# A cross-attention and FFN kernel on eight cores: the projection's centring work is put behind the first score products

## The chip, the cores and the metric

One Trainium2 chip, eight cores. Every core runs the same program on its own two batches of 128 rows; the weights are repeated. The time is the device time of the slowest core, in microseconds (us). Three runs of the kernel before give a median of 52.93 us (52.89 to 53.55).

## The reference

Two batches per core, each with 128 rows of 256 values in `x` and 128 rows of 64 in `ctx_512`.

```
n  = layernorm(x)                       # 256 wide: 16 heads of 16, 4 groups of 4 heads
p  = softmax(n_head @ ctx_group.T / 4)  # keys and values are both ctx_512, one group for 4 heads
x1 = x + (p @ ctx) @ Wc.T + bc
t  = layernorm(x1)
r  = top 4 of softmax(t @ w_router), renormalised, times expert_scale
mix = amplitudes squared, normalised over 8 bases; weights of the 8 bases = sum over the 4 experts
z  = sum over k of weight_k * silu(t @ w_gate_k) * (t @ w_up_k)      # 8 bases of 128
out = x1 + z @ w_down + (silu(t @ shared_gate) * (t @ shared_up)) @ shared_down
```

## The kernel before, in words

Everything is written out by hand: each engine has one list of calls, and semaphores join them. Products that need more than the rounded type holds are made from a high part and a remainder (`hi`, `lo`); of the FFN's weights each piece of 512 columns is rounded (`weight_hi`, on ScalarE L576 or on GpSimd L364), and its remainder is taken by GpSimd in two halves (`weight_lo`, L370) or by VectorE (L1085).

**Attention.** For each batch n, VectorE takes row statistics (`stats_of`, L1042) and centres the rows (`center`, L1054), GpSimd raises the variance to -1/2 (`rsqrt`, L334), VectorE writes the high part of q (`q_hi`, L1061) and its remainder (`q_lo`, L1067; L1074 for the first half of batch 0), and a third copy of q is written by ScalarE for batch 0 and by GpSimd for batch 1 (`q_again`, L499 and L359). TensorE transposes the parts of k (`transpose_k`, L718; its remainder comes from GpSimd, `k_lo`, L338) and of q (`transpose_q`, L730; half h is 0 or 1), and ScalarE or VectorE copies them out of PSUM (L511, L516, L1080). `max_scores(n, v)` (L743) forms the score products of unit v only to find the row maxima, which VectorE takes (`maxima`, L1093) and writes into q. `transpose_q_max` (L757) transposes q with its maxima, ScalarE copies it out (L526, L521), and `scores` (L772) gives the shifted scores, of which ScalarE takes exponentials (L537, L532). `values` (L791) multiplies them with the values.

**The projection.** The columns' mean of `Wc` over its rows is taken off, so that the projected rows have mean zero. `mean_projection` (L701) multiplies a matrix of 1/256 with `wc_sb` on TensorE, `evacuate_wbar` (L480) copies the mean out on ScalarE, `center_projection` (L352) subtracts it on GpSimd, `transpose_projection` (L709) transposes the four blocks on TensorE, and `evacuate_wcT` (L486) copies them out on ScalarE. The result is needed by `values(0, 1)`, which uses the same PSUM bank, and by `project` (L822).

**The start.** TensorE opens with 18 products of constants (`keep_warm`, L694). All loads are issued by SyncE's queue, in program order: batch 0's rows, `ctx_512`, `Wc`, batch 1's rows, the bias, four pieces of gate and up weights, the router's weights, the shared weights and the rest.

**ScalarE around the second batch's scores.** Its list reads, from the exponentials of (1, 0) on: `exps(1, 0)`, `split_router_hi` (L562, waits for the router's weights), `weight_hi(2)` (L576), `evacuate_q_max(1, 1)` (L521). TensorE's `scores(1, 2)` waits for the last of them.

Of the kernel before, what the change touches and what calls it, by code (L numbers as in the profile page):

```python
# [44 lines left out]
def build(nc, x, ctx_in, wc, bc, w_router, w_gate, w_up, w_down, amplitudes, expert_scale,  # L45
# [20 lines left out]
    with ExitStack() as stack:  # L66
# [50 lines left out]
        rows = sb("rows", [P, B, D])  # L117
# [76 lines left out]
        x_loaded, ctx_loaded, wc_loaded, bias_loaded = sems("x_loaded"), sem("ctx_loaded"), sem("wc_loaded"), sem("bias_loaded")  # L194
# [104 lines left out]
        @block.sync  # L299
        def _(sp):  # L300
            sp.dma_start(rows[:, 0, :], x[0]).then_inc(x_loaded[0], 16)
            sp.dma_start(ctx_sb[:, :, :], ctx_in.rearrange("b t d -> t b d")).then_inc(ctx_loaded, 16)
            sp.dma_start(wc_sb[:, :, :], wc.rearrange("(m p) d -> p m d", p=P)).then_inc(wc_loaded, 16)
            sp.dma_start(rows[:, 1, :], x[1]).then_inc(x_loaded[1], 16)
            sp.dma_start(bias_bc[:, :], bc.partition_broadcast(P)).then_inc(bias_loaded, 16)
            for i, (src, half) in enumerate(((w_gate, 0), (w_up, 0), (w_gate, 1), (w_up, 1))):
                sp.dma_start(piece(w_all, i), src.rearrange("(c p) n -> p c n", p=P)[:, :, half * W:(half + 1) * W]
                             ).then_inc(w_loaded[i], 16)
            sp.dma_start(router_sb[:, :, :], w_router.rearrange("(c p) n -> p c n", p=P)).then_inc(router_loaded, 16)
            sp.dma_start(w_all[:, :, SH:SH + SI], shared_gate.rearrange("(c p) n -> p c n", p=P)).then_inc(w_loaded[4], 16)  # L310
            sp.dma_start(w_all[:, :, SH + SI:SH + 2 * SI], shared_up.rearrange("(c p) n -> p c n", p=P)
                         ).then_inc(w_loaded[4], 16)
            sp.dma_start(amp[:, :, :], amplitudes).then_inc(amp_loaded, 16)
            sp.dma_start(escale[:, :], expert_scale.rearrange("(e a) -> e a", a=1)).then_inc(amp_loaded, 16)
            sp.dma_start(down_sb[:, 0, :], w_down).then_inc(down_loaded, 16)
            sp.dma_start(down_sb[:, 1:3, :], shared_down.rearrange("(c p) n -> p c n", p=P)).then_inc(down_loaded, 16)
            for n in range(B):
                sp.wait_ge(out_done, n + 1)
                sp.dma_start(out[n], out_sb[n][:, :]).then_inc(out_stored[n], 16)
            for n in range(B):  # L320
                sp.wait_ge(out_stored[n], 16)

        @block.gpsimd
        def _(pool):
# [6 lines left out]
            def rsqrt(n):  # L331

                pool.wait_ge(var_done, n + 1)
                nc.gpsimd.tensor_tensor(rstd[n][:, :], var_eps[n][:, :], neg_half[:, 0:1], ALU.pow).then_inc(rstd_done, 1)  # L334
# [6 lines left out]
            def copy_values(n):  # L341
                pool.wait_ge(consts_made, CONSTS)
                pool.wait_ge(ctx_loaded, 16)
                nc.gpsimd.tensor_copy(v_ones[n][:, :, 0:DH], ctx_sb[:, n, :].rearrange("t (g d) -> t g d", d=DH)
                                      ).then_inc(v_done[n], 1)

            def center_projection():

                pool.wait_ge(wc_loaded, 16)
                pool.wait_ge(wbar_done, 1)  # L350
                for m in range(KC):
                    nc.gpsimd.tensor_tensor(wc_c[:, m, :].rearrange("p (h g r) -> p h g r", h=HALVES, g=GROUPS),  # L352
                                            by_half(wc_sb[:, m, :]),
                                            wbar[:, :].rearrange("p (h g r) -> p h g r", h=HALVES, g=GROUPS),
                                            ALU.subtract).then_inc(wc_c_done, 1)
# [81 lines left out]
            k_lo(1)  # L437
            copy_values(1)
            copy_values(0)
            center_projection()  # L440
            rsqrt(1)
            q_again(0)
            q_again(1)
            center_bias()
# [27 lines left out]
        def _(act):  # L472
# [4 lines left out]
            def evacuate_wbar():  # L477

                act.wait_ge(wbar_ps, 1)
                nc.scalar.activation(wbar[:, :].rearrange("p (h g r) -> p h g r", h=HALVES, g=GROUPS),  # L480
                                     by_half(ps_w[:, 0:D]), ACT.Copy).then_inc(wbar_done, 1)

            def evacuate_wcT():

                act.wait_ge(wcT_ps, 1)
                nc.scalar.activation(wcT_c[:, :, :].rearrange("p c n -> p (c n)"), ps_w[:, :], ACT.Copy  # L486
                                     ).then_inc(wcT_done, 1)
# [26 lines left out]
            def evacuate_qT(n, p):  # L514
                act.wait_ge(qT_ps[n], p + 1)
                nc.scalar.activation(qT[n][:, p, :, :].rearrange("r j s -> r (j s)"), ps_q[p][:, :],  # L516
                                     ACT.Copy).then_inc(qT_done[p][n], 2)
# [6 lines left out]
            def evacuate_q_max_first(half):  # L524
                act.wait_ge(q_max_ps[0], 1)
                nc.scalar.activation(q_maxT[0][:, 0, 2 * half:2 * half + 2, :].rearrange("r j s -> r (j s)"),  # L526
                                     ps_qmax[:, 2 * S * half:2 * S * (half + 1)], ACT.Copy).then_inc(q_max_done[0], 1)
# [7 lines left out]
            def exps_first(a):  # L535
                act.wait_ge(score_ps[0], 1)
                nc.scalar.activation(probs[0][0][:, 2 * a:2 * a + 2, :].rearrange("t x s -> t (x s)"),  # L537
                                     ps_score[0][:, 2 * S * a:2 * S * (a + 1)], ACT.Exp,
                                     scale=SCORE_SCALE).then_inc(probs_done[0], 1)
# [14 lines left out]
            def mean_of_bias():  # L554

                act.wait_ge(bias_loaded, 16)
                nc.scalar.activation(bias_share[:, :], bias_bc[:, :], ACT.Copy, scale=1.0 / D,
                                     accum_out=bias_mean[:, 0:1]).then_inc(bias_mean_done, 1)
# [68 lines left out]
            normalize_first()  # L627
            q_again(0)
            q_again(1)
            evacuate_wbar()  # L630
            evacuate_kT(0)
            evacuate_kT(1)
            evacuate_qT(0, 1)
            mean_of_bias()
            evacuate_wcT()
            evacuate_q_max_first(0)
            evacuate_q_max_first(1)
            evacuate_qT(1, 0)
            exps_first(0)
            exps_first(1)  # L640
            exps(0, 1)
            evacuate_q_max(0, 1)
            evacuate_qT(1, 1)
# [46 lines left out]
        def _(pe):  # L690
# [256 lines left out]

            keep_warm(18, bank[3])
            pe.wait_ge(const_made, 1)
            mean_projection()  # L950
            transpose_k(0)
            transpose_q(0, 0)
            transpose_q(0, 1)
            transpose_k(1)
            max_scores(0, 0)
            max_scores(0, 1)
            transpose_projection()
            transpose_q_max(0, 0)
            max_scores(0, 2)
            transpose_q(1, 0)  # L960
            max_scores(0, 3)
            scores(0, 0)
            scores(0, 1)
            max_scores(1, 0)
# [422 lines left out]
```

## Time and profile before

| | us |
|---|---|
| median of three runs | 52.93 (52.89 to 53.55) |
| the profiled execution | 52.83 |
| longest span in it, core 5 | 50.6 |
| shortest span in it, core 3 | 48.9 |

The span runs from a core's first instruction to its last; the 2.2 us between span and time lie around it. On the slowest core TensorE (PE) is busy for 43.0 us, the load of its weights (PEld) for 34.1, VectorE (DVE) for 32.2, GpSimd (POOL) for 31.5 and ScalarE (ACT) for 29.0. Those are means over stages with different limits: between 10 and 16 us DVE is hardly ever idle, between 16 and 25 us ACT is the fullest, and from 24 us on PE is. Spans differ from core to core by 1.7 us, though all run one program, so cores are compared with each other below.

### The profile page before, as it was taken

The numbers are of one execution on the slowest core, as the hardware profiler recorded it, in microseconds if no ns is written. First come the engines' busy times: TensorE is split into PE (matmuls) and PEld (weight loads), VectorE is DVE, ScalarE is ACT, GpSimd is POOL, SyncE is SP. The second block draws the span as 40 slices with busy tenths as digits, with TensorE's granted clock in tenths as the row PEclk, the third lists the DMA queues.
The fourth block names the chain that finished last, engine by engine and source line by source line (L and its number), as shares of the span: only waits on it lengthen the run. The fifth ranks groups of instructions, "written<-read, shape, count | busy, mean of one in ns | idle before, by whom it ended". The sixth has DMA issues, their size and how long they took to land.

```text
span 50.5 us, 992 instructions; the slowest of 8 cores (48.9 to 50.6 us)
## 1 busy us (share of the span) xinstructions
PE 43.1 (85%) x281; PEld 34.3 (68%) x281; DVE 32.3 (64%) x124; ACT 28.9 (57%) x68; POOL 31.6 (62%) x43
## 2 busy tenths in 40 slices
PE   3997199986997999179999999999999999899800
PEld 3773188955874959077588896898868888699500
DVE  2986540699899294500868975790999995963020
ACT  4802803497795989999989667393226503760200
POOL 3204700953799999999992999996000599886000
PEclk9999999999999999999999999999999999999999
DMA  0436589979997992000000000000000000000302
GB/s 0 130 88 178 144 177 185 105 144 230 387 372 197 356 317 77 0 0 0 6 0 0 0 0 0 0 0 13 0 0 0 0 0 0 0 0 0 104 13 91
DMA packets 3876, 4.19 MB, mean 83 GB/s; under 512 B 800, under 2 KB 2848, under 8 KB 3872
## 3 DMA queue, kind: packets, MB, share of 16 engines
q1 hardware_dynamic: 3872, 4.14, 30.8%
q8 instruction: 2, 0.03, 0.2%
q14 instruction: 2, 0.02, 0.1%
HBM read 3.88 MB, written 0.26 MB: 82 GB/s over the span
## 4 chain that ended last, share of the span: by engine, by line
PE 74%; DVE 8%; issue 7%; ACT 5%; ACTq 0%
PE bank L864 26%; PE bank L694 8%; PE bank L791 4%; PE bank L701 4%; PE bank L772 4%; PE bank L822 4%; PE bank L743 3%; PE bank L730 3%; PE bank L940 3%; PE bank L844 2%; DVE q_parts L1093 2%; PE bank L945 2%; PE bank L832 1%; DVE qT L1080 1%; PE bank L799 1%
## 5 line engine op out<-in xcount | busy, mean ns | idle before, releaser
L370 POOL TENSOR_TENSOR w_lo<-w_all,w_hi 128x512 fp32r<-128x512 f32 x8 | 11.4, 1439 | 0.2
L864 PE MATMUL bank<-w_hi,yT_hi 128*128 128x512 f32 (+1 forms) x22 | 9.1, 414 | 0.0
L864 PE MATMUL bank<-w_lo,yT_hi 128*128 128x512 f32 (+1 forms) x22 | 8.2, 374 | 0.0
L864 PE MATMUL bank<-w_hi,yT_lo 128*128 128x512 f32 (+1 forms) x22 | 8.2, 374 | 0.0
L1093 DVE TENSOR_REDUCE q_parts<-bank 128x4 fp32r<-128x512 f32 x8 | 5.3, 683 | 1.1 <-PE bank L743 1.1
L1205 DVE SCALAR_TENSOR_TENSOR bases<-bank,coeff,gated 128x128 f32<-128x128 f32 x16 | 4.7, 341 | 0.6 <-PE bank L864 0.5
L864 PEld LDWEIGHTS bank<-w_hi,yT_lo 128*128 128x128 f32 x22 | 4.1, 188 | 0.8
L694 PE MATMUL bank<-const-bfloat16-1.0 128*128 128x256 bf16 x18 | 4.0, 418 | 0.8 <-PEq L1374 0.8
L772 PE MATMUL bank<-q_maxT,kT 128*128 128x256 f32 x16 | 3.4, 312 | 1.4 <-ACT q_maxT L521 1.4
L864 PEld LDWEIGHTS bank<-w_hi,yT_hi 128*128 128x128 f32 x22 | 4.2, 191 | 0.5
L864 PEld LDWEIGHTS bank<-w_lo,yT_hi 128*128 128x128 f32 x22 | 4.2, 189 | 0.5
L418 POOL TENSOR_TENSOR sum<-bases 128x512 f32<-128x512 f32 x1 | 1.3, 1299 | 4.9 <-DVE bases L1205 4.9
L532 ACT ACTIVATE probs<-bank 128x512 f32<-128x512 f32 x7 | 4.1, 599 | 0.2
L772 PEld LDWEIGHTS bank<-q_maxT,kT 128*128 128x128 f32 x16 | 2.3, 190 | 2.4 <-ACT q_maxT L521 2.0
L606 ACT ACTIVATE tanh_g<-bank,rstd 128x512 f32<-128x512 f32 x4 | 2.8, 688 | 1.9 <-PE bank L864 1.8
L364 POOL TENSOR_TENSOR w_hi<-w_all,const-float32-1.0 128x1024 fp32r<-128x1024 f32 x2 | 3.8, 1898 | 0.0
L694 PEld LDWEIGHTS bank<-const-bfloat16-1.0 128*128 128x128 bf16 x18 | 2.6, 147 | 1.7 <-issue 0.7
L743 PE MATMUL bank<-kT,qT 128*128 128x256 f32 x16 | 3.6, 313 | 0.0
L701 PE MATMUL bank<-wc_sb,average 128*128 128x256 f32 x4 | 2.0, 667 | 1.4 <-issue 1.4
L576 ACT ACTIVATE w_hi<-w_all 128x1024 fp32r<-128x1024 f32 x3 | 3.1, 1050 | 0.0
L352 POOL TENSOR_TENSOR wc_c<-wc_sb,wbar 128x256 f32<-128x256 f32 x2 | 1.4, 735 | 2.4 <-ACT wbar L480 2.4
L334 POOL TENSOR_TENSOR rstd<-var_eps,neg_half 128x1 f32<-128x1 f32 x2 | 1.2, 582 | 2.7 <-DVE var_eps L1050 2.7
(147 smaller groups left out, 112.6 us busy)
## 6 DMA issues: line engine op xcount, KB each, us to landing
w_all<-in_L_ffn_w_gate SPq DMA_DIRECT2D x2, 512.0 KB, 9.3
w_all<-in_L_ffn_w_up SPq DMA_DIRECT2D x2, 512.0 KB, 10.9
rows<-in_x SPq DMA_DIRECT2D x2, 128.0 KB, 3.4
wc_sb<-in_L_xattn_Wc SPq DMA_DIRECT2D x1, 256.0 KB, 4.4
w_all<-in_L_ffn_shared_w_gate SPq DMA_DIRECT2D x1, 256.0 KB, 9.6
w_all<-in_L_ffn_shared_w_up SPq DMA_DIRECT2D x1, 256.0 KB, 9.6
down_sb<-in_L_ffn_shared_w_down SPq DMA_DIRECT2D x1, 256.0 KB, 7.7
out<-out_sb SPq DMA_DIRECT2D x2, 128.0 KB, 1.7
```

Source lines behind the costliest of these rows:

```text
L364: nc.gpsimd.tensor_tensor(piece(w_hi, i), piece(w_all, i), nc.const_aps.tensor(1.0, [P, KC, W], F32), ALU.mult).then_inc(w_hi_done[i], 1)
L370: nc.gpsimd.tensor_tensor(piece(w_lo, i)[:, c, :], piece(w_all, i)[:, c, :], f32(piece(w_hi, i)[:, c, :]), ALU.subtract).then_inc(w_lo_don ...
L532: nc.scalar.activation(probs[n][v][:, :, :].rearrange("t x s -> t (x s)"), ps_score[v % 2][:, :], ACT.Exp, scale=SCORE_SCALE).then_inc(pro ...
L576: nc.scalar.activation(piece(w_hi, i), piece(w_all, i), ACT.Copy).then_inc(w_hi_done[i], 1)
L606: nc.scalar.activation(tanh_g[half][n][:, :], ffn_bank(n, "gate", half)[:, :], ACT.Tanh, scale=rstd2[n][:, 1:2]).then_inc(tanh_done[n], 1)
L694: nc.tensor.matmul(dst[:, 0:W // 2], ones[:, 0:P], ones[:, 0:W // 2], start=True, stop=True)
L701: t = nc.tensor.matmul(ps_w[:, 0:D], average[:, :], wc_sb[:, m, :], start=(m == 0), stop=(m == KC - 1))
L743: t = nc.tensor.matmul(ps_max[p][:, 2 * T * j:2 * T * (j + 1)], qT[n][:, h, 2 * p + j, :], kT[:, n, p, :, :].rearrange("r a t -> r (a t)") ...
L772: t = nc.tensor.matmul(ps_score[p][:, 2 * S * a:2 * S * (a + 1)], kT[:, n, p, a, :], q_maxT[n][:, h, 2 * p:2 * p + 2, :].rearrange("r j s ...
L864: t = nc.tensor.matmul(ffn_bank(n, what, half)[:, 0:width], l[n][:, c, :], r[:, c, col:col + width], start=(c == 0 and i == 0), stop=(c == ...
L1093: nc.vector.tensor_reduce(places[:, p, :, :, 3 * DH], ps_max[p][:, :].rearrange("s (j a t) -> s j a t", a=2, t=T), AX.X, ALU.max).then_inc ...
L1205: nc.vector.scalar_tensor_tensor(out=bases[n][:, k, :], in0=src, scalar=coeff[n][:, k:k + 1], in1=gated[half][n][:, i * I:(i + 1) * I], op ...
```

## The change

Nothing is added or removed. Five moves are made:

- the load of batch 1's rows is issued before the load of `Wc`, not behind it;
- on TensorE `mean_projection` goes from ahead of all transposes to behind `max_scores(0, 1)`, and `transpose_projection` from there to behind `max_scores(0, 3)`;
- on ScalarE `evacuate_wbar`, `mean_of_bias` and `evacuate_wcT` go behind the copies and exponentials that the diff shows;
- on GpSimd `rsqrt(1)` goes ahead of `center_projection`.

```diff
@@ SyncE
+            sp.dma_start(rows[:, 1, :], x[1]).then_inc(x_loaded[1], 16)
             sp.dma_start(wc_sb[:, :, :], wc.rearrange("(m p) d -> p m d", p=P)).then_inc(wc_loaded, 16)
-            sp.dma_start(rows[:, 1, :], x[1]).then_inc(x_loaded[1], 16)
@@ GpSimd
+            rsqrt(1)
             center_projection()
-            rsqrt(1)
@@ ScalarE
-            evacuate_wbar()
             evacuate_kT(0)
             evacuate_kT(1)
             evacuate_qT(0, 1)
-            mean_of_bias()
-            evacuate_wcT()
+            evacuate_wbar()
             evacuate_q_max_first(0)
             evacuate_q_max_first(1)
+            mean_of_bias()
             evacuate_qT(1, 0)
             exps_first(0)
             exps_first(1)
+            evacuate_wcT()
             exps(0, 1)
@@ TensorE
-            mean_projection()
             transpose_k(0)
             transpose_q(0, 0)
             transpose_q(0, 1)
             transpose_k(1)
             max_scores(0, 0)
             max_scores(0, 1)
-            transpose_projection()
+            mean_projection()
             transpose_q_max(0, 0)
             max_scores(0, 2)
             transpose_q(1, 0)
             max_scores(0, 3)
+            transpose_projection()
             scores(0, 0)
             scores(0, 1)
```

The compiled order on TensorE, from the constants' products on (L701 is the mean, L709 its transposes; L718 and L730 transpose k and q, L743 are the score products for the maxima, L757 transposes q with maxima, L772 are the shifted scores):

```order
 L694 MATMUL bank<-const-bfloat16-1.0 128x256 x18
-L701 MATMUL bank<-wc_sb,average 128x256 x2
 L718 MATMUL bank<-ident_r,k_parts 128x128 x4
 L730 MATMUL bank<-ident_r,q_parts 128x128 x8
 L718 MATMUL bank<-ident_r,k_parts 128x128 x4
 L743 MATMUL bank<-kT,qT 128x256 x4
-L709 MATMUL bank<-ident_f,wc_c 128x128 x4
+L701 MATMUL bank<-wc_sb,average 128x256 x2
 L757 MATMUL bank<-ident_r,q_parts 128x128 x4
 L743 MATMUL bank<-kT,qT 128x256 x2
 L730 MATMUL bank<-ident_r,q_parts 128x128 x4
 L743 MATMUL bank<-kT,qT 128x256 x2
+L709 MATMUL bank<-ident_f,wc_c 128x128 x4
```

The first transposes stand directly behind the constants' products now, and the second batch's first q transposes (the L730 in the lower half) stand between the mean and its own transposes.

GpSimd at the same place (L334 is the power -1/2 of batch 1, L352 the centring of the projection, L359 the third copies of batch 1's q, which the L730 of batch 1 wait for):

```order
 L344 COPY v_ones<-ctx_sb 128x4x16 [waits ctx_loaded,consts_made] x2
+L334 TENSOR_TENSOR rstd<-var_eps,neg_half 128x1 [waits var_done]
 L352 TENSOR_TENSOR wc_c<-wc_sb,wbar 128x256 [waits wbar_done,wc_loaded]
 L352 TENSOR_TENSOR wc_c<-wc_sb,wbar 128x256
-L334 TENSOR_TENSOR rstd<-var_eps,neg_half 128x1 [waits var_done]
 L359 TENSOR_TENSOR q_parts<-q_parts,const-float32-1.0 128x4x2x16 [waits q_hi_done1] x2
```

The centring, which waits for the mean from TensorE by way of ScalarE, still stands ahead of the q copies L359.

## Rows read from the trace of the kernel before

**Rows 1.** Spans and mean granted TensorE clock by core.
```profile
core 4: 50.4 us, clock 1.000
core 5: 50.6 us, clock 0.994
```
**Rows 2.** Chain of waits, core 5: start us, length us, what.
```profile
0.78 4.00 PE bank L694 x18
...
5.98 2.04 PE bank L701 x4
...
21.61 0.51 PE bank L772 x2
```
**Rows 3.** Timeline of PE, core 5: start, length, engine, line, operation, idle before.
```profile
9.61 0.87 PE L743 MATMUL bank<-kT,qT 128*128 128x256 f32 x4
10.32 0.60 PE L709 MATMUL bank<-ident_f,wc_c 128*128 128x128 f32 x4
...
12.48 0.50 PE L730 MATMUL bank<-ident_r,q_parts 128*128 128x128 f32 x4 [0.16 <-DVE q_parts L1067]
...
14.44 0.47 PE L743 MATMUL bank<-kT,qT 128*128 128x256 f32 x2
15.31 0.50 PE L730 MATMUL bank<-ident_r,q_parts 128*128 128x128 f32 x4 [0.40 <-issue]
```
**Rows 4.** Timeline of PE, core 1.
```profile
5.95 1.10 PE L701 MATMUL bank<-wc_sb,average 128*128 128x256 f32 x4 [1.18 <-issue]
...
7.18 0.85 PE L730 MATMUL bank<-ident_r,q_parts 128*128 128x128 f32 x8
...
11.50 0.50 PE L730 MATMUL bank<-ident_r,q_parts 128*128 128x128 f32 x4 [0.15 <-DVE q_parts L1067]
```
**Rows 5.** Timeline of DVE, core 5.
```profile
4.99 0.32 DVE L1074 TENSOR_TENSOR q_parts<-normed,q_parts 128x128 fp32r<-128x128 f32 x1
...
6.76 0.43 DVE L1042 BATCH_NORM_STATS2 stats<-rows 128x6 f32<-128x256 f32 x1 [1.06 <-DMA rows<-in_x]
9.04 0.42 DVE L1080 CAST qT<-bank 128x256 fp32r<-128x256 f32 x1 [1.85 <-PE bank L730]
...
10.16 1.27 DVE L1093 TENSOR_REDUCE q_parts<-bank 128x4 fp32r<-128x512 f32 x2
...
11.66 0.72 DVE L1067 SCALAR_TENSOR_TENSOR q_parts<-xc,rstd,q_parts 128x64 fp32r<-128x64 f32 x2
...
13.93 1.28 DVE L1067 SCALAR_TENSOR_TENSOR q_parts<-xc,rstd,q_parts 128x64 fp32r<-128x64 f32 x2
```
**Rows 6.** Timeline of DVE, core 1.
```profile
7.72 0.42 DVE L1080 CAST qT<-bank 128x256 fp32r<-128x256 f32 x1 [0.52 <-PE bank L730]
```
**Rows 7.** Timeline of POOL, core 5.
```profile
4.39 0.59 POOL L338 TENSOR_TENSOR k_parts<-ctx_sb,k_parts 128x64 fp32r<-128x64 f32 x2
...
8.60 1.43 POOL L352 TENSOR_TENSOR wc_c<-wc_sb,wbar 128x256 f32<-128x256 f32 x2 [3.19 <-ACT wbar L480]
...
11.70 0.40 POOL L359 TENSOR_TENSOR q_parts<-q_parts,const-float32-1.0 128x128 fp32r<-128x128 f32 x1 [0.83 <-DVE q_parts L1061]
```
**Rows 8.** Timeline of ACT, core 5.
```profile
8.06 0.39 ACT L480 ACTIVATE wbar<-bank 128x256 f32<-128x256 f32 x1 [2.63 <-PE bank L701]
...
11.11 0.60 ACT L486 ACTIVATE wcT_c<-bank 128x512 f32<-128x512 f32 x1
...
15.91 0.60 ACT L516 ACTIVATE qT<-bank 128x512 fp32r<-128x512 f32 x1 [0.61 <-PE bank L730]
...
19.72 0.41 ACT L562 ACTIVATE router_hi<-router_sb 128x256 fp32r<-128x256 f32 x1
```
**Rows 9.** Timeline of ACT, core 4.
```profile
19.56 0.42 ACT L562 ACTIVATE router_hi<-router_sb 128x256 fp32r<-128x256 f32 x1 [0.74 <-DMA router_sb<-in_L_ffn_w_router]
```
**Rows 10.** SyncE's queue, core 5: the issue; then, by transfer, KB and us to landing.
```profile
7.33 0.95 SPq L309 DMA_DIRECT2D router_sb<-in_L_ffn_w_router  x1
...
router_sb<-in_L_ffn_w_router SPq DMA_DIRECT2D x1, 128.0 KB, 10.8
```

## The prediction, made before the changed kernel ran

> **What bounds the kernel now.** I read the spans of all cores first, because the time is the slowest core's. Core 5 has 50.6 us and core 4 has 50.4 [rows 1]; cores 0 and 2 read 50.5 and 50.2 in the same view, and the other four 48.9 to 49.5. One program, so something early differs between cores. The chain of waits on core 5 says where it runs: through 18 products of constants until 4.78, an idle stretch, the mean of the projection at 5.98 for 2.04 us, and later the scores that begin at 21.61 [rows 2]. The timelines of PE on two cores give the first difference: the mean takes 2.04 us on core 5 and 1.10 on core 1 [rows 2, 4]. The granted clock of both stretches reads 1.00, but the same instructions need almost twice the time, so I take core 5 (and 0 and 2, where the mean takes 2.05 and 2.04) to have been at 1.2 GHz there and core 1 at 2.4, after the same idle stretch behind the constants' products. That costs core 5 some 1.0 us: its second q transposes begin at 12.48, core 1's at 11.50 [rows 3, 4]. The timeline of ACT on core 4 gives the second difference. Core 4 was at 2.4 GHz, and yet it is slow, since ACT waits 0.74 us for the router's weights and splits them only at 19.56 [rows 9]; core 5 does so at 19.72 with no wait [rows 8]. Behind the router ACT has one rounding and then the copy that PE's scores at 21.61 wait for [rows 2]. From there on PE is nearly full, and the order is fixed, so the start of `router_hi` carries the end: 19.72 goes with a span of 50.6 and 19.56 with 50.4, a distance of 30.9 in both.
>
> So the sum has one target: when does ACT reach the router's weights, and are they there?
>
> **Step 1, the head.** The mean is taken out from in front of the transposes. The first k remainder is ready at 4.39 plus half of 0.59, 4.7 [rows 7], and PE is free at 4.78 [rows 2]; the k transposes start at 4.8 and not behind the mean. The q transposes need the remainder that ends at 4.99 + 0.32 = 5.31 [rows 5]. At 2.4 GHz DVE's first copy of qT starts 7.72 - 7.18 = 0.54 us behind their start [rows 4, 6]: 5.85. In DVE's list the statistics of batch 1 stand before it. They started at 6.76 when their rows landed [rows 5]. In the load's new, third place lay `Wc`, which PE began to use at 5.98 [rows 2] and which is twice as large, so 6.0 is the late end for the rows; then 0.43 of statistics [rows 5] gives 6.4. Early end 6.1, and I take 6.3 for the qT copy, against 9.04 on core 5 and 7.72 on core 1.
>
> **Step 2, maxima and mean.** Maxima start 10.16 - 9.04 = 1.12 behind the qT copy and take 1.27 for two [rows 5]: 7.4 to 8.7. PE's score products start 9.61 - 9.04 = 0.57 behind it, 6.87, and hand over 10.32 - 9.61 = 0.71 later [rows 3]: the mean starts at 7.58. Its weights are in the place that batch 1's rows had, landed 6.76 [rows 5], so the load is hidden by 0.8 us; without that cover each us later than 7.6 is a us lost. At 1.10 us [rows 4] the mean ends at 8.68. PE has nothing else to do then, for the next transposes wait for the maxima until 8.7: the mean itself is paid by that gap.
>
> **Step 3, what comes late next.** The mean's copy on ACT starts 0.04 behind it (5.98 + 2.04 against 8.06), the centring on POOL 0.54 after that [rows 2, 7, 8], at 9.26, and takes 1.43 [rows 7]: 10.69. In POOL's queue the third copy of batch 1's q stands behind it: 0.40 more [rows 7], 11.09. Before, DVE released the second q transposes. By DVE alone they could now start 12.48 - 10.16 = 2.32 behind the maxima, 9.7, or 10.3 if the remainders of q stretch from 0.72 to the 1.28 us that the later pair shows beside a busy POOL [rows 5]. POOL gives 11.1, and that counts. Core 5 gains 12.48 - 11.1 = 1.4, core 1 only 0.4. About 1 us of the earlier start is thus handed back to the centring, which was harmless while it ran ahead of everything.
>
> **Step 4, to the third q transposes.** On core 5 PE works from 12.48 to 14.44 + 0.47 = 14.91, 2.43 us, and then waits for DVE until 15.31 [rows 3]. Now the four transposes of the projection lie inside: 0.60 by their row [rows 3], about 0.5 since the last overlaps its follower. 11.1 + 2.43 + 0.5 = 14.0. DVE's last remainder began 13.93 - 12.48 = 1.45 behind the transposes and took 1.28 [rows 5]: 11.1 + 2.73 = 13.8, not later. So 14.0 against 15.31.
>
> **Step 5, ACT.** From those transposes to the router's split it is 19.72 - 15.31 = 4.41 [rows 3, 8]. The copy of the transposed projection, 0.60, now lies between exponentials; ACT's idle 0.61 before its qT copy takes part of it [rows 8]. Bounds 0 and 0.60, taken 0.3, as the idle time shrinks when PE comes earlier. ACT arrives at 14.0 + 4.4 + 0.3 = 18.7. The mean of the bias moves within idle time and costs nothing; its users on POOL come later. POOL's long list of remainders starts earlier with it.
>
> **Step 6, are the weights there?** The router's load is the tenth, behind the same bytes as before. On core 5 it landed at 7.33 + 10.8 = 18.1 [rows 10], on core 4 at 19.56 [rows 9]; computed likewise, cores 0, 2 and 7 have 18.1, 18.8 and 18.5, cores 1, 3 and 6 15.4, 17.8 and 15.8. The change does not touch it. So core 4 in this execution would split at 19.56 again and keep its 50.4, while core 5 would come down by 1.0, to 49.6. The sum against the profiled execution's 52.83: between -0.2 (this execution's loads) and -1.0 (all loads there by 18.7). The latest load of eight cores differs from run to run; I take 19.3, between this one's latest two (18.8 and 19.56) and nearer the latter, since the latest counts: 19.3 + 30.9 = 50.2, so 52.4 us. The profiled time is 0.1 below the median shown; I leave that in the range.
>
> **Rivals.** *A, the router's load decides* (my forecast, **0.50**): 52.4, within 52.0 and 52.9. *B, the loads are early*: every core gets step 5's arrival, 49.6 + 2.2 = 51.8, and down to 51.3 if the qT copy and ACT come at the early ends. For it: five of the eight landings lie at 18.1 or below. Against it: one in eight suffices to spoil it. **0.20**. *C, the gain is eaten on the core*: a core is still at 1.2 GHz when the moved mean runs, which costs 2.04 - 1.10 = 0.94 [rows 2, 4] on the path through POOL, or the late `Wc` costs as much; ACT arrives at 19.7 or a little later, 52.8 to 53.3. For it: three of eight cores were low until about 9 us. Against it: the idle 1.2 us ahead of the mean shrinks to nothing, and the cores at 2.4 GHz differ in nothing else that the trace shows. **0.20**. *D, slower*: one core's clock stays low beyond some 9.5 us, so that the score products and transposes at 10 to 14 us run at half speed as well. The price: 0.94 for the mean, 0.5 for the k and q transposes, 0.4 for the score products [rows 3], and about 0.9 on step 4's 2.4 us of PE work: 18.7 + 2.7 = 21.4, 1.7 behind core 5's 19.72, 54.5 us; 54.0 where it lasts half as long. It decides from one core out of eight. For it: behind the constants' products PE now has 16 transposes and the waits between them where the long products of the mean stood. Against it: cores 0, 2 and 5 rose to 2.4 GHz within just such q transposes, at about 9.1 us, with no idle time ahead, though the mean stood before those. **0.10**.
>
> The Trainium skill, page "TensorE: Matmul & The Clock Gate", section "Part 4: PE-mode transpose", says that transposes do not count as busy time for the clock gate as other products do. By that rule the moved mean takes away what brings the clock up, and D's 54.0 to 54.5 would be the result. The three cores' rise during q transposes speaks only weakly against it, for the mean was ahead of them.
>
> **Numbers.** A measurement of this kernel tells about 2% from no change: 51.87 to 53.99 us. Faster by more: most of B and a little of A, 0.19. Slower by more: D, 0.10. Within: 0.71. The range 51.5 to 53.3 takes in A, C and two thirds of B, and leaves out D.
>
> **What would show it.** In the new profile: k transposes at 4.8 and the first qT copy at 6.1 to 6.4 (step 1); the mean at 7.6 for 1.1 us on every core (step 2; 2.0 us is C or D); the second q transposes at about 11.1, released by POOL's L359 (step 3; by DVE at 10 means that the centring was cheaper than I think); the third q transposes near 14.0; ACT at the router's split at 18.7 on most cores, and a wait for `router_sb` on the slowest core (A) or on none (B). A slowest core without such a wait and with a split later than 19 would prove my sum wrong on the core itself, and a latest landing far from 19.3 would move the time one for one.

## The result, and the profile of the changed kernel

The changed kernel is slower: 1.022 times the time of before, with an interval of 1.017 to 1.027. Its profiled execution took 54.4 us, against 52.83 of the one in front and 52.4 forecast, outside the stated range of 51.5 to 53.3. (The median of its six runs is 55.11 us; three of them, at 55.6 to 55.8, were disturbed ones and are left out of the ratio.) Its longest span is 52.1 us where it was 50.6 [rows 1]. Spans and granted clocks of four cores:

```profile
core 0: 50.1 us, clock 0.966
core 1: 52.1 us, clock 0.967
...
core 4: 52.1 us, clock 0.967
...
core 6: 50.3 us, clock 1.000
```

Seven of the eight cores have a mean granted clock near 0.967 now, where the lowest before was 0.994. Only core 6 kept 1.000, and it is among the two shortest. (A core near 0.966 is nothing new in itself: among the later executions of the kernel before, one of 53.15 us has four of them, others none to three. Here it is seven of eight, in all three executions that enter the ratio.) The page of core 4 shows where the clock went, in 40 slices of 1.3 us:

```profile
PEclk9999999999999655999999999999999999999999
```

The dip is three slices long, around 17 to 21 us. Core 6 had no such dip, so it is read first; it is the program as the sum saw it. PE there (start, length, engine, line, operation, idle time before and its releaser):

```profile
4.85 0.50 PE L718 MATMUL bank<-ident_r,k_parts 128*128 128x128 f32 x4 [0.67 <-POOL k_parts L338]
...
7.24 1.02 PE L701 MATMUL bank<-wc_sb,average 128*128 128x256 f32 x4
...
10.92 0.50 PE L730 MATMUL bank<-ident_r,q_parts 128*128 128x128 f32 x4 [1.70 <-POOL q_parts L359]
...
15.14 0.50 PE L730 MATMUL bank<-ident_r,q_parts 128*128 128x128 f32 x4 [1.67 <-issue]
```

The first three rows stand at the forecast or up to 0.3 us ahead of it (4.8, 7.6, 11.1). The last one does not: 15.14 against 14.0. Ahead of it PE is idle for 1.67 us. What it waited for is in DVE's timeline of the same core:

```profile
11.76 0.69 DVE L1093 TENSOR_REDUCE q_parts<-bank 128x4 fp32r<-128x512 f32 x1 [1.45 <-PE bank L743]
12.37 2.67 DVE L1067 SCALAR_TENSOR_TENSOR q_parts<-xc,rstd,q_parts 128x64 fp32r<-128x64 f32 x2
```

The last two remainders of q take 2.67 us; they took 1.28 before [rows 5]. They end at 15.04, and the transposes that need them start 0.10 later. By the view of the tile `q_parts` (least, median and greatest duration in ns, then first and last start) the two are far from equal:

```profile
L1067 DVE SCALAR_TENSOR_TENSOR q_parts<-xc,rstd,q_parts x2: 823/1374/1924, 12.4 to 13.1; 128x64 fp32r<-128x64 f32 x2
```

The second starts at 13.1 and takes 1924 ns. GpSimd, same core:

```profile
8.83 1.48 POOL L352 TENSOR_TENSOR wc_c<-wc_sb,wbar 128x256 f32<-128x256 f32 x2 [1.08 <-ACT wbar L480]
10.28 0.75 POOL L359 TENSOR_TENSOR q_parts<-q_parts,const-float32-1.0 128x128 fp32r<-128x128 f32 x2
...
13.07 1.89 POOL L364 TENSOR_TENSOR w_hi<-w_all,const-float32-1.0 128x1024 fp32r<-128x1024 f32 x1
```

The rounding `weight_hi(0)` runs from 13.07 to 14.96 and the remainder of 64 columns lasts all but as long. Before, the same rounding began at 15.09 on core 5, when that pair was all but done (13.93 + 1.28 = 15.21) [rows 5].

Now core 4, one of the two slowest. PE:

```profile
5.56 0.50 PE L718 MATMUL bank<-ident_r,k_parts 128*128 128x128 f32 x4 [1.29 <-POOL k_parts L338]
...
11.44 0.51 PE L730 MATMUL bank<-ident_r,q_parts 128*128 128x128 f32 x4 [1.69 <-POOL q_parts L359]
...
15.67 0.51 PE L730 MATMUL bank<-ident_r,q_parts 128*128 128x128 f32 x4 [1.67 <-issue]
```

It has the same two idle stretches, 1.69 and 1.67 us, and then, by stretch (us; busy time of PE, PEld, DVE, ACT and POOL with their instructions, granted clock, DMA share, GB/s):

```profile
17.00:18.00 1.00, 1.00 (x9) 1.00 (x7) 0.07 (x1) 0.92 (x3) 1.00 (x1) 0.62 1.04 354
18.00:20.00 2.00, 2.00 (x16) 1.24 (x14) 1.36 (x4) 0.97 (x2) 1.92 (x2) 0.50 0.77 249
```

PE is full and at 0.50 of its clock, which is 1.2 GHz, from about 17.2 us to 20.7. So ACT splits the router late; core 4, then core 6:

```profile
21.54 0.41 ACT L562 ACTIVATE router_hi<-router_sb 128x256 fp32r<-128x256 f32 x1
```
```profile
19.55 0.41 ACT L562 ACTIVATE router_hi<-router_sb 128x256 fp32r<-128x256 f32 x1
```

Neither row has a wait for `router_sb`, and no core has one. From the third q transposes to the split it is 5.87 us on core 4 and 4.41 on core 6; 4.41 is also what it was before. The difference, 1.46 us, goes with the clock; the experiment that fills the gaps tests it.

The other slowest core, core 1, got there in another way. ACT and PE:

```profile
4.76 0.51 ACT L493 ACTIVATE k_parts<-ctx_sb 128x128 fp32r<-128x128 f32 x2 [2.42 <-DMA ctx_sb<-in_ctx]
```
```profile
5.81 0.72 PE L718 MATMUL bank<-ident_r,k_parts 128*128 128x128 f32 x4 [1.03 <-POOL k_parts L338]
6.33 1.21 PE L730 MATMUL bank<-ident_r,q_parts 128*128 128x128 f32 x8
...
8.82 1.44 PE L701 MATMUL bank<-wc_sb,average 128*128 128x256 f32 x4
...
12.84 0.59 PE L730 MATMUL bank<-ident_r,q_parts 128*128 128x128 f32 x4 [1.97 <-POOL q_parts L359]
```

Its `ctx_512` landed 1.6 us later than core 5's (ACT at 4.76 against 3.16), so the k transposes start at 5.81. The eight q transposes take 1.21 us instead of 0.90, at 1.2 GHz. The mean starts at 8.82, not 7.24. Such late landings were there before as well, on core 4 for one:

```profile
4.72 0.51 ACT L493 ACTIVATE k_parts<-ctx_sb 128x128 fp32r<-128x128 f32 x2 [2.38 <-DMA ctx_sb<-in_ctx]
```

There they cost nothing, since the mean stood on PE until 7.0. Cores 1, 2 and 7 are of this kind: their clock falls as well, at 12.4 to 13.1 us behind the first idle stretch (1.88 to 1.97 us), but DVE's long pair hides that, and from the third q transposes to the split it is 4.41 again. Cores 3, 4 and 5 are of the other kind: early enough, and then at 1.2 GHz where PE is the bound. (Core 4 had a late `ctx_512` too, ACT's first use being at 4.51, but its head ran at 2.4 GHz: its mean starts at 7.76, only 0.5 us behind core 6's.) Core 0 fell at 11.1, behind the first stretch, at no cost. So six cores carry one of two different losses, a late start or a fall where PE is the bound, and the two happen to give much the same span, 51.6 to 52.1.

### The profile page after: what moved, and what is told of

Its sections match the earlier page's. It is cut to its first block, busy times and chain, and to the rows that moved or that the text cites. A ratio compares the mean times of both kernels' runs of the same rounds, so it can differ in the third digit from the quotient of the medians.

```text
span 52.1 us, 992 instructions; the slowest of 8 cores (50.1 to 52.1 us)
## 1 busy us (share of the span) xinstructions
PE 42.4 (81%) x281; PEld 33.8 (65%) x281; DVE 33.7 (65%) x124; ACT 29.0 (56%) x68; POOL 31.5 (61%) x43
## 4 chain that ended last, share of the span: by engine, by line
PE 68%; issue 8%; POOL 5%; ACT 4%; DMA 4%; DVE 4%; POOLq 0%; ACTq 0%
PE bank L864 25%; PE bank L791 5%; PE bank L743 5%; PE bank L772 5%; DMA rows<-in_x 4%; PE bank L730 3%; PE bank L822 3%; PE bank L940 3%; PE bank L844 2%; POOL wc_c L352 2%; PE bank L799 2%; PE bank L945 2%; PE bank L701 2%; PE bank L718 2%; PE bank L757 1%
## 5 line engine op out<-in xcount | busy, mean ns | idle before, releaser
L772 PE MATMUL bank<-q_maxT,kT 128*128 128x256 f32 x16 | 3.6, 328 | 1.4 <-ACT q_maxT L521 1.4
L730 PE MATMUL bank<-ident_r,q_parts 128*128 128x128 f32 x16 | 1.9, 249 | 3.4 <-POOL q_parts L359 1.7
L772 PEld LDWEIGHTS bank<-q_maxT,kT 128*128 128x128 f32 x16 | 2.4, 202 | 2.8 <-ACT q_maxT L521 2.4
L694 PE MATMUL bank<-const-bfloat16-1.0 128*128 128x256 bf16 x18 | 3.5, 377 | 0.8 <-PEq L1374 0.8
L743 PE MATMUL bank<-kT,qT 128*128 128x256 f32 x16 | 4.1, 345 | 0.0
L730 PEld LDWEIGHTS bank<-ident_r,q_parts 128*128 128x128 f32 x16 | 1.6, 140 | 3.7 <-issue 3.7
L1067 DVE SCALAR_TENSOR_TENSOR q_parts<-xc,rstd,q_parts 128x64 fp32r<-128x64 f32 x6 | 3.6, 644 | 0.0
L334 POOL TENSOR_TENSOR rstd<-var_eps,neg_half 128x1 f32<-128x1 f32 x2 | 1.2, 583 | 4.0 <-DVE var_eps L1050 4.0
```

Of the source, the lines that this page charges most:

```text
L694: nc.tensor.matmul(dst[:, 0:W // 2], ones[:, 0:P], ones[:, 0:W // 2], start=True, stop=True)
L730: t = nc.tensor.transpose(ps_q[h][:, (2 * p + j) * S:(2 * p + j + 1) * S].bitcast(F32R), q_block(n, h, p, j), ident_r[:, :])
L743: t = nc.tensor.matmul(ps_max[p][:, 2 * T * j:2 * T * (j + 1)], qT[n][:, h, 2 * p + j, :], kT[:, n, p, :, :].rearrange("r a t -> r (a t)") ...
L772: t = nc.tensor.matmul(ps_score[p][:, 2 * S * a:2 * S * (a + 1)], kT[:, n, p, a, :], q_maxT[n][:, h, 2 * p:2 * p + 2, :].rearrange("r j s ...
L1067: nc.vector.scalar_tensor_tensor(out=q_place(n, h, 1)[:, :, j], in0=half_of(xc[n], h)[:, :, j], scalar=rstd[n][:, 0:1], in1=f32(q_place(n, ...
```

## The experiments

The theory after this reading has three parts. **Queue:** the centring ahead of the q copies on GpSimd, and the rounding that its earlier list brings beside DVE's remainders, make two idle stretches on PE. **Clock:** behind those PE falls to 1.2 GHz. **Head:** with the mean gone, a late `ctx_512` and a slow start are on the path. The rivals: the swap of the two loads alone did it, or the clock alone did it. Every ratio is against the kernel before in the same series. In the series of the moves alone, `ctx_512` first, the longer head and the late transposes, the executions of the kernel before that enter the ratios took 53.8 us, against 53.0 to 53.3 in the others, so the ratios of that series read about 1% low beside the others.

### Undoing the loads or the order

**The load alone.** Only SyncE's order is changed; all engines keep the order of before.

```diff
+            sp.dma_start(rows[:, 1, :], x[1]).then_inc(x_loaded[1], 16)
             sp.dma_start(wc_sb[:, :, :], ...).then_inc(wc_loaded, 16)
-            sp.dma_start(rows[:, 1, :], x[1]).then_inc(x_loaded[1], 16)
```

> The kernel before with only the load of batch 1's rows put ahead of Wc. The load theory: Wc lands some 0.8 us later and, since the mean still stands at TensorE's head, the mean starts at 6.7 to 6.9 instead of 6.0 and all behind it slips by that: 53.6 to 54.0 us. Rival (the loads' order is harmless): within 0.3 us of before, mean at 6.0.

Measured: 1.017 (1.006 to 1.028), 54.15 us. PE, core 3:

```profile
7.08 2.04 PE L701 MATMUL bank<-wc_sb,average 128*128 128x256 f32 x4 [2.31 <-issue]
```

The mean waits for `Wc` until 6.4 to 7.1 on the eight cores instead of 5.4 to 6.2. Alone the swap costs nearly as much as the whole change, yet it is not how the change lost its time: there the mean starts on no core with a wait for `Wc`, and putting the loads back makes it slower still. The load is right only together with the moves, and the moves only with the load, as the reverse shows:

**The moves alone.** The changed kernel with `Wc` loaded ahead of batch 1's rows again (the same two lines put back).

> The changed kernel with the loads in the order of before (Wc ahead of batch 1's rows). Load theory: batch 1's statistics wait for the rows until 6.3 to 7.1 again, the qT copy behind them starts at 6.8 to 7.5 instead of 6.0 to 7.1, so 0.3 to 0.7 us more on cores with early ctx and nothing on the others: 54.4 to 54.9. Rival (loads' order harmless once the mean is moved): 54.4.

Measured: 56.29 us beside 53.77 of the kernel before; no interval could be given. Against the changed kernel the swap back costs some 2.1 us by the profiled executions (56.52 - 54.4); the two stem from different series. Stretches of core 1, columns as above:

```profile
9.00:11.00 2.00, 2.00 (x9) 1.53 (x7) 1.96 (x6) 0.02 (x1) 0.26 (x1) 0.50 1.05 407
...
15.00:17.00 2.00, 2.00 (x12) 1.85 (x10) 2.00 (x3) 1.70 (x5) 2.00 (x3) 0.50 0.92 289
17.00:19.00 2.00, 1.41 (x13) 0.76 (x12) 1.83 (x3) 0.89 (x2) 1.92 (x3) 0.50 0.11 37
```

Batch 1's rows reach DVE only at 7.15 there, qT's copy stands behind them in its list, and the clock falls twice, at 7.7 us until 11 and at 14.5 until 21. I had counted the rows' delay alone, and not the clock, so 56.3 lies far above the 54.4 to 54.9 expected.

**`ctx_512` first.** The changed kernel, with the load of `ctx_512` issued ahead of batch 0's rows.

> The changed kernel with ctx's load issued first, ahead of batch 0's rows. Cover theory: ctx lands between 3.1 and 4.7 us from core to core in the kernel before too, where the mean stood ahead of the k transposes and hid it; in the changed kernel a late ctx moves the k transposes from 4.8 to 5.8 and, together with a low clock in the head, makes the slowest cores. With ctx first it lands by 4.0 on all cores, k transposes start at 4.8 to 5.2, and cores 52 us long for that reason come down to 51 at most; those that fall at 16 us stay near 51.5: 53.6 to 54.0. Rival (ctx's place in the queue is not what makes it late, its many small rows are): landing spread as before and 54.4.

Measured: 1.064 (1.053 to 1.076), 57.36 us, far outside what I expected. Core 7, DVE and then GpSimd:

```profile
5.08 0.43 DVE L1042 BATCH_NORM_STATS2 stats<-rows 128x6 f32<-128x256 f32 x1 [2.15 <-DMA rows<-in_x]
```
```profile
6.00 0.60 POOL L334 TENSOR_TENSOR rstd<-var_eps,neg_half 128x1 f32<-128x1 f32 x1 [4.48 <-DVE var_eps L1050]
6.57 0.59 POOL L338 TENSOR_TENSOR k_parts<-ctx_sb,k_parts 128x64 fp32r<-128x64 f32 x2
```

`ctx_512` came at 2.6 to 3.4 us, but the rows of batch 0 came late, and the remainder of k stands behind `rsqrt(0)` in GpSimd's list, so it had to wait for rows it does not use. k was ready later than before: the k transposes start at 5.7 to 7.0 us.

### The queue

**q copies ahead of the centring.**

```diff
             rsqrt(1)
-            center_projection()
             q_again(0)
             q_again(1)
+            center_projection()
```

> The changed kernel with GpSimd's copies of batch 1's q ahead of the centring of the projection. GpSimd theory: the second q transposes start at about 9.9 (DVE's remainder releases them) instead of 10.9 to 11.4, the centring ends near 11.6 and the projection's transposes wait for it; the third q transposes come at about 14.0 instead of 15.1; 1.0 us less than the changed kernel, about 53.3. Clock theory: the idle stretch of 1.7 us is cut in two, no core falls to 1.2 GHz at 11 to 12 us. Rival (GpSimd's order is not what counts, the late ctx and the head's clock are): second transposes earlier, but the time stays at 54.2 to 54.6.

Measured: 0.987 (0.972 to 1.003), 52.70 us, against 1.022 for the changed kernel: one move on GpSimd is worth some 3.4%, more than the 1 us expected. PE, core 6:

```profile
10.09 0.50 PE L730 MATMUL bank<-ident_r,q_parts 128*128 128x128 f32 x4 [0.16 <-DVE q_parts L1067]
...
12.08 0.66 PE L709 MATMUL bank<-ident_f,wc_c 128*128 128x128 f32 x4 [1.18 <-POOL wc_c L352]
...
13.89 0.46 PE L730 MATMUL bank<-ident_r,q_parts 128*128 128x128 f32 x4
```

DVE releases the second q transposes again, the rounding starts at 14.07, behind the remainder pair (1.13 us), and the third q transposes come at 13.9. A gap of 1.18 us is left ahead of the projection's transposes, since the centring is late for them. The gap is as long on all eight cores, and five of them are at 1.2 GHz behind it, which I had not expected; core 0:

```profile
13.00:15.00 2.00, 2.00 (x13) 2.00 (x11) 0.62 (x1) 1.48 (x4) 2.00 (x3) 0.50 0.96 223
```

**The rounding held back** until the remainders are done (lines below 446 shift by one).

```diff
             add_bias(1)
+            pool.wait_ge(q_lo_done[1], 4)
             weight_hi(0)
```

> The changed kernel with one wait more: GpSimd starts rounding the first weight piece only when batch 1's q remainders are written. If it is GpSimd's rounding beside them that stretches DVE's pair of remainders (2.67 us against 1.28 before), the pair takes 1.2 to 1.4 us, the third q transposes start at 14.0 instead of 15.1, the idle stretch ahead of them falls to 0.5 us, and the clock no longer falls at 16 us: 53.0 to 53.6 us. Rival (the stretch has another cause, such as the strided writes): the pair stays at 2.3 us or more and the time at 54.4.

Measured: 1.014 (1.006 to 1.022), 53.89 us. Core 6, DVE and GpSimd:

```profile
12.62 1.02 DVE L1068 SCALAR_TENSOR_TENSOR q_parts<-xc,rstd,q_parts 128x64 fp32r<-128x64 f32 x2
```
```profile
13.72 1.89 POOL L364 TENSOR_TENSOR w_hi<-w_all,const-float32-1.0 128x1024 fp32r<-128x1024 f32 x1 [0.35 <-DVE q_parts L1068]
```

The pair takes 1.02 us instead of 2.67, so the rounding beside it is the cause of the stretch. The time itself stays above the 53.0 to 53.6 expected, because of other cores. Where the clock stayed up (cores 4 and 6) the third q transposes start at 13.5 and 13.7 and the spans are 49.3 and 49.2, 1.1 below core 6 of the changed kernel. Cores 0, 2 and 3, whose k came early too, still fall at 11 us, behind the first gap alone, and have them at 14.8. Cores 1 and 7, with a late `ctx_512` and a slow head, stay at 52, and core 5 fell as early as 7.7 us.

### The clock

**Both gaps filled** with products of constants into a free bank.

```diff
             max_scores(0, 2)
+            pe.wait_ge(qT_done[1][0], 2)
+            keep_warm(14, ps_q[1])
             transpose_q(1, 0)
...
             max_scores(1, 1)
+            keep_warm(14, ps_q[1])
             transpose_q(1, 1)
```

> The changed kernel with 14 products of constants in each of TensorE's two idle stretches (ahead of the second and of the third q transposes of batch 1). Clock theory: the granted clock is 1.00 on all cores after 9 us, the cores that fell at 16 us reach the router's split at 19.6 instead of 21.1 to 21.5; cores whose ctx landed late keep 21.4, so the slowest core gains little: 54.0 to 54.4. If the clock's fall alone is what made the change slow: 52.6 to 52.9. Rival (clock harmless): 54.4, and the third-to-fourth stage times unchanged.

Measured: 1.025 (1.016 to 1.033), 54.45 us. No clock falls behind the filled gaps (core 7, at 0.967, was low from 8 to 11 us, ahead of them), and the cores whose k came early split the router at 19.5 to 19.9, where three of the changed kernel needed until 21.1 to 21.5. But the longest span stays:

```profile
core 3: 52.2 us, clock 1.000
```

PE of that core shows the other path, a late `ctx_512` and a slow head:

```profile
5.80 0.72 PE L718 MATMUL bank<-ident_r,k_parts 128*128 128x128 f32 x4 [1.02 <-POOL k_parts L338]
6.32 1.21 PE L730 MATMUL bank<-ident_r,q_parts 128*128 128x128 f32 x8
...
8.82 1.62 PE L701 MATMUL bank<-wc_sb,average 128*128 128x256 f32 x4
```

It splits the router at 21.65, as core 1 of the changed kernel did at 21.46 with its fall. So the clock's falls do cost the three cores some 1.6 us, but they are not the sole cause.

**A longer head:** 23 products of constants at the start instead of 18.

```diff
-            keep_warm(18, bank[3])
+            keep_warm(23, bank[3])
```

> The changed kernel with 23 products of constants at the head instead of 18. Clock theory: they bridge the idle stretch up to a late ctx at 5.8 us, so all cores run the first transposes at 2.4 GHz (eight q transposes in 0.90 us, not 1.21), and late-ctx cores start the mean by 8.1 instead of 8.8; cores with an early ctx lose 0 to 0.7. The falls at 11 and 16 us stay: 53.9 to 54.5. Rival (idle time in the head is not what keeps the clock low there): two or three cores still show 1.2 us for the q transposes.

Measured: 1.016 (1.005 to 1.028), 54.83 us. PE, core 3:

```profile
6.10 1.02 PE L730 MATMUL bank<-ident_r,q_parts 128*128 128x128 f32 x8
...
8.11 1.03 PE L701 MATMUL bank<-wc_sb,average 128*128 128x256 f32 x4
```

The mean takes 1.03 us on every core, so the head is mended, at the price of k transposes that do not start before 5.3. The falls behind the two gaps are still there, and the time with them: 54.83 us is above the 53.9 to 54.5 expected and no gain on the changed kernel's 54.4. What the slow head costs by itself no run has isolated.

**Rounding held and first gap filled:** both edits above together, with the fill in the first gap only.

> The changed kernel with both repairs that leave its orders alone: the wait that keeps GpSimd's rounding off the q remainders, and 14 products of constants in the idle stretch ahead of the second q transposes. Clock theory: with the wait alone three cores fell to 1.2 GHz at 11 us and started the third q transposes at 14.8 instead of 13.6; filled, all cores with an early ctx start them at 13.5 to 13.8 and split at 18.1 to 18.4, and only late ctx with a low clock in the head stays (third transposes at 15.2 to 16): 52.7 to 53.4 us, 0.5 to 1 less than with the wait alone. Rival (that fall costs nothing): 53.9 again.

Measured: 0.996 (0.991 to 1.002), 53.11 us. All clocks are 0.999 or 1.000. PE, core 0:

```profile
9.95 1.74 PE L695 MATMUL bank<-const-bfloat16-1.0 128*128 128x256 bf16 x14
11.80 0.52 PE L731 MATMUL bank<-ident_r,q_parts 128*128 128x128 f32 x4
...
14.36 0.50 PE L731 MATMUL bank<-ident_r,q_parts 128*128 128x128 f32 x4
```

On cores with early k the third q transposes now start at 13.6 to 13.7, where the sum had 14.0. Holding alone gave 1.014, filling (of both gaps) alone 1.025, both give 0.996: the two costs stand beside each other, and one of them alone hides the other. This is the changed kernel with two of its three faults taken out and every order kept: the time of before, and no gain. The third is left: the longest cores, 3 and 4 with 50.9 us, have a late `ctx_512` (4.16 and 4.37 at ACT) and a slow head (1.83 and 1.73 us for the mean), and split the router at 19.9 and 20.0, as late as the latest core of before (19.93).

### Is there a faster version?

**The projection's transposes later still.** The q copies ahead of the centring, and `transpose_projection` behind `max_scores(1, 1)`, where the centring is long done.

```diff
-            transpose_projection()
             scores(0, 0)
             scores(0, 1)
             max_scores(1, 0)
             transpose_q_max(0, 1)
             max_scores(1, 1)
+            transpose_projection()
```

(On ScalarE `evacuate_wcT` goes behind `evacuate_q_max(0, 1)`.)

> GpSimd's q copies ahead of the centring, and besides TensorE's transposes of the projection behind max_scores(1, 1) and ScalarE's copy of them behind the copy of the second q maxima. Queue theory: in the run with the q copies first TensorE then waited for the centring in front of those transposes (0.8 to 1.5 us, and five cores fell to 1.2 GHz behind it); with them behind max_scores(1, 1) the scores start at about 11.0 instead of 12.0, the third q transposes at 12.8 to 13.2 instead of 13.8 to 15.4, no core falls before 16 us, and ACT reaches the router's weights at 17.5 to 18 on cores with an early ctx: 51.3 to 52.3, now with waits for the router's load. Rival (the centring's place no longer matters once the q copies are first): 52.5 to 52.9 again.

Measured: 0.975 (0.958 to 0.992), 53.12 us. The median lies above the 51.3 to 52.3 expected, and the interval is wide. The third q transposes start at 12.0 to 12.8 on six cores, and with the 1.18 us gap gone no core falls before 20 us. Now ACT comes before the router's weights do on five cores, by 0.50 to 2.16 us. Core 2, ACT and PE:

```profile
19.16 0.42 ACT L562 ACTIVATE router_hi<-router_sb 128x256 fp32r<-128x256 f32 x1 [1.89 <-DMA router_sb<-in_L_ffn_w_router]
```
```profile
21.07 0.50 PE L772 MATMUL bank<-q_maxT,kT 128*128 128x256 f32 x2 [3.38 <-ACT q_maxT L521]
```

This is the wait of [rows 9], grown from 0.74 to 1.89 us, and PE is idle for 3.38 us behind it. It is the case that the prediction called A. The wait did not decide the changed kernel only because that kernel never got there early enough.

**The router's load earlier:** that kernel, with the router's weights issued behind the second piece of gate and up weights.

```diff
+                if i == 1:
+                    sp.dma_start(router_sb[:, :, :], ...).then_inc(router_loaded, 16)
-            sp.dma_start(router_sb[:, :, :], ...).then_inc(router_loaded, 16)
```

> The run with late transposes of the projection, with the load of the router's weights issued ahead of the third and fourth weight pieces. Load theory: there ACT waited 0.5 to 2.2 us for these weights on several cores, which also left TensorE idle for up to 3.6 us ahead of the scores of (1, 2), with the clock low behind it. Landed two pieces earlier (by 15 to 16.5 us), the wait moves to the third weight piece (landed about 17) or goes: no core splits later than 18.3, the slowest span falls from 51.2 to 49.5 or less, 51.3 to 51.9 us. Rival (the third piece then lands as late as the router did): 52.4 to 53.1 again.

Measured: 0.970 (0.961 to 0.978), 52.00 us. Only one core still waits in this place, 0.41 us for the next piece of weights. The interval overlaps that of the kernel with the late transposes, so what this load is worth in time is not shown, only that the wait for it is gone.

**The copy of q ahead of the router on ScalarE:** `evacuate_q_max(1, 1)` goes ahead of `split_router_hi` and `weight_hi(2)`, again on the kernel with the late transposes.

> The run with late transposes of the projection, with ScalarE's copy of the last q maxima ahead of the router's split and the third piece's rounding. Load theory: TensorE's scores (1, 2) no longer wait for loads; they start at 18 to 18.5 on every core, TensorE's idle stretch there shrinks to below 1 us and no core falls to 1.2 GHz at 20 us. ScalarE's 1.5 us of rounding and a late router's load come to lie ahead of the exponentials (1, 1): 51.3 to 52.3 us. Rival (the wait only moves to the exponentials): 52.4 to 53.1.

Measured: inconclusive. The six runs lie between 51.35 and 54.59 us, median 53.70, and no interval comes out of them. In the profiled one core 5 waits 1.72 us for the router and is the longest with 50.2.

**Both.**

> Both of the last two together. If each takes away part of the wait for loads: 50.9 to 51.7 us, some 3 to 4% below the kernel before. If they act on the same wait, as the earlier load alone: 51.3 to 51.9.

Measured: 0.966 (0.959 to 0.973), 51.40 us, the fastest of all, below both the kernel before and the changed one. Core 3, the longest there with 49.3 us, ACT:

```profile
17.00 0.42 ACT L563 ACTIVATE router_hi<-router_sb 128x256 fp32r<-128x256 f32 x1
18.11 1.06 ACT L577 ACTIVATE w_hi<-w_all 128x1024 fp32r<-128x1024 f32 x1 [0.69 <-DMA w_all<-in_L_ffn_w_gate]
```

The split starts at 17.0, 2.7 us ahead of before [rows 8], yet this core's span is only 1.3 shorter. ACT waits 0.69 us for a piece of weights, and PE for ACT:

```profile
19.39 0.71 PE L823 MATMUL bank<-attnT,wcT_c 128*128 128x128 f32 x4 [1.61 <-ACT attnT L548]
```

On the seven other cores this idle time is 0.80 us and no clock falls near it; here the clock is at 0.50 from 20.6 to 24.2. Cores 1, 5 and 6, whose splits start at 16.9 to 17.1 too, have spans of 47.6 to 47.7. So on this core a late load costs some 1.6 us, about half of it as a fall of the clock. That is read from one execution and not tested.

## Why the prediction was wrong

**Steps 1 to 3 held where `ctx_512` came early.** There the k transposes start at 4.8 to 4.9, qT's first copy at 5.96 on core 6 (said: 6.1 to 6.4), the mean at 7.2 to 7.5 for 1.03 us (said: 7.58), and the second q transposes at 10.9 to 11.2, released by L359 as said. But step 1 took the landing of `ctx_512` from core 5 alone. On cores 1, 2, 4 and 7 it was 1.3 to 1.6 us later, and the mean that used to cover this was what the change removed. The k transposes start 0.6 to 1.0 us late there. On core 4 the mean comes 0.5 us late; on cores 1, 2 and 7, with q and k transposed at 1.2 GHz, 1.3 to 1.6.

**Step 4 is the step that failed on every core.** It said 14.0; the row of core 6 says 15.14. The term is DVE's remainder pair, taken at 1.28 us from a row of before and measured at 2.67. The sentence "POOL's long list of remainders starts earlier with it" stood in step 5 and was followed no further: the list begins with the rounding, and 13.07 to 14.96 lies upon the pair. The experiment that held the rounding back took the pair to 1.02.

**Step 5** put 0.3 us on ACT's extra copy; core 6 shows 4.41 from transposes to split, just as before, so it was 0. It failed too, by a term that it did not hold: PE at 1.2 GHz, 1.46 us, the largest of core 4's terms. **Step 6** and rival A, my forecast, did not come to bear, as no core waited for the router.

For core 4 the terms add up: 18.7 forecast, + 0.34 for second q transposes at 11.44 instead of 11.1 (the late `ctx_512`), + 1.33 for the pair (15.67 - 11.44 = 4.23 instead of 2.9), + 1.46 for the clock, - 0.3 of step 5, is 21.53; the row says 21.54. From there to the span's end it is 30.6, near the 30.9 that the prediction carried. For core 1, as long, they are others: 18.7, + 1.74 for second q transposes at 12.84 (late `ctx_512` and slow head), + 1.31 for the pair (17.05 - 12.84 = 4.21), - 0.3, is 21.45; the row says 21.46.

**The rivals.** C's condition, a mean that still meets 1.2 GHz, came true in part on cores 1, 2 and 7 (1.29 to 1.44 us instead of 1.03), and is in their late start. D had the size (54.0 to 54.5) and the right resource, at 0.10. Its mechanism was another one, so that the size fits is luck. It had the clock stay low from the head on, for lack of the long products of the mean. Every core was at 2.4 GHz by about 10 us: the transposes L757 behind the mean take 0.53 to 0.57 us on all eight. The clock then fell again, behind idle time that my sum did contain (the mean ended at 8.68 and the second q transposes began at 11.1, with six short products between) and that I priced as mere waiting. The rule of the Trainium skill's page "TensorE: Matmul & The Clock Gate", section "Part 4: PE-mode transpose", which the prediction put beside D, is not what decided: on core 3 of the changed kernel the eight q transposes take 1.23 us, at 1.2 GHz, and the mean behind the next products 1.02, so the clock rose without the mean.

The chance of 0.71 for "no change" rested on the thought that a lost gain ends at zero. It ended below zero, since the head lost its cover (the mean), the pair lost its place ahead of the rounding, and the idle time had a price of its own.

## What to carry to other kernels

When a queue moves up, read what its next long instruction will now run beside, not only what waits behind it. Price an idle stretch of TensorE as idle time plus the stretch at 1.2 GHz that may follow, unless the engine that sets the path there is another one. And look up the spread over the cores of every landing that an edit uncovers: the slowest of eight decides, and what was hidden on all of them says nothing of its spread.

## What the runs showed of the hardware

**A VectorE operation with two tensors in SBUF waited out a GpSimd one.** A remainder of 64 columns, some 0.5 us by itself (1.02 for the pair with the rounding held back), took 1924 ns beside a rounding of 1.89 us on GpSimd that began at about the same time. The Trainium skill's page "SBUF — State Buffer", section "SBUF: two separate sides", says that a VectorE operation with two SBUF inputs and a GpSimd one that reads SBUF share a pair of ports, which the first of them holds as an exclusive lock for its whole instruction; the trace agrees, as the rounding began first (13.07 against 13.1) and the two ended within 0.1 us of each other.

**Idle stretches of TensorE of 1.7 to 2.0 us went ahead of 1.2 GHz for some 3.4 us, and filling them kept the clock up behind them.** Four cores of the changed kernel fell behind one stretch of 1.7 to 2.0 us, three behind a second one, core 6 behind neither, though its stretches are as long as theirs (1.70 and 1.67 us); in the kernel with the q copies first one of 1.18 us stood on all eight cores, and five fell behind it. The price was 1.5 us where PE was the bound and nothing where DVE was. What spared core 6, and the three cores there, stays open.

**A granted clock of 1.00 in the first 9 us does not say that TensorE ran at 2.4 GHz:** the same mean takes 2.04 or 1.10 us at that reading [rows 2, 4].

**The landing of `ctx_512` differs by up to 1.8 us between cores,** 3.1 to 4.9 us by ACT's first use, mostly near one end or the other, on other cores each time, in all kernels that issue it second. Issued first it was there by 2.6 to 3.4 on all eight cores, at the price of batch 0's rows, which then came at 3.7 to 5.1. What spreads it stays open. So does what a kernel with `evacuate_q_max(1, 1)` moved by itself is worth.
